# Attention scores of two heads issued alternately on the two row halves of TensorE, output projection moved to another PSUM tile, step order rewritten

### What does this kernel compute?

```python
def _L1_gnn_ref(seq_inputs, Wq, bq, Wk, bk, Wv, bv, Wf, bf, graph_mask):
    q = _heads(seq_inputs @ Wq + bq)
    k = _heads(seq_inputs @ Wk + bk)
    v = _heads(seq_inputs @ Wv + bv)
    scores = jnp.einsum('bhqd,bhkd->bhqk', q, k) / np.sqrt(HEAD_SIZE)
    bias = jnp.where(graph_mask, 0.0, NEG)[:, None]
    probs = jax.nn.softmax(scores + bias, axis=-1)
    ctx = jnp.einsum('bhqk,bhkd->bhqd', probs, v)
    ctx = ctx.transpose(0, 2, 1, 3).reshape(seq_inputs.shape[0], seq_inputs.shape[1], H)
    return ctx @ Wf + bf
...
x = _layernorm(x + _L0_gnn_ref(x, adj, ...), axis=-1)
x = _layernorm(x + _L1_gnn_ref(x, ..., adj), axis=-1)
x = _layernorm(x + _L2_gnn_ref(x, adj, ...), axis=-1)
x = _layernorm(x + _L3_gnn_ref(x, adj, ...), axis=-1)
```

### What was edited?

The two score calls of a pair of heads become one, which issues the two mask matmuls and then the twelve score matmuls alternately for the even and the odd head. The score signal counts pairs. A pair is issued when both banks of ps_b are free. The output projection accumulates in ps_t and no longer in ps_h. The order of the work is rewritten on TensorE, ScalarE and VectorE, with projections cut into parts between the heads' operations. The mask is negated on ScalarE and no longer on VectorE. The last attention step, which leads into layer 2, is reordered in the same manner, with the gate ahead of the relative scores.

```diff
-                def score(g, h):
+                def score_pair(g, j):
...
-                    pe.wait_ge(pt_lo_ready.sem, pt_lo_ready.at(g, h - 1))
-                    r = (h % 2) * DH
-                    nc.tensor.matmul(ps_b[:, h % 2, :], ident_bf[:, :],
-                                     neg_mask[g.p][:, :, :].rearrange("p t k -> p (t k)"), start=True, stop=False,
-                                     skip_group_check=True)
+                    pe.wait_ge(pt_lo_ready.sem, pt_lo_ready.at(g, 2 * j))
+                    for i in range(2):
+                        nc.tensor.matmul(ps_b[:, i, :], ident_bf[:, :],
+                                         neg_mask[g.p][:, :, :].rearrange("p t k -> p (t k)"), start=True, stop=False,
+                                         skip_group_check=True)
                     for t in range(NT):
-                        dst = ps_b[:, h % 2, t * N:(t + 1) * N]
-                        for i, (q_part, k_part) in enumerate(((0, 0), (0, 1), (1, 0))):
-                            last = nc.tensor.matmul(dst, qT[g.p][r:r + DH, q_part, h // 2, t * P:(t + 1) * P],
-                                                    kT[g.p][r:r + DH, k_part, h // 2, :], start=False,
-                                                    stop=(i == 2), skip_group_check=True)
+                        for q_part, k_part in ((0, 0), (0, 1), (1, 0)):
+                            for i in range(2):
+                                r = i * DH
+                                last = nc.tensor.matmul(ps_b[:, i, t * N:(t + 1) * N],
+                                                        qT[g.p][r:r + DH, q_part, j, t * P:(t + 1) * P],
+                                                        kT[g.p][r:r + DH, k_part, j, :], start=False,
+                                                        stop=(q_part == 1), skip_group_check=True)
                     last.then_inc(s_ready.sem, 1)
...
                 def transpose_att(g):
                     pe.wait_ge(att_ready.sem, att_ready.at(g))
+                    pe.wait_ge(y_ready.sem, y_ready.at(g.prev()))
                     transpose_tiles(att_flat).then_inc(attT_ready.sem, 1)
...
+                    project_part(slot_of[ATT, WF], att_hi, att_lo, t, k, True, ps_t)
...
                 def att_step(g):   # TensorE
                     n, b, ahead = g.next(), g.prev(), g.next().next()
+                    finish = is_att(b)
+                    project_q(n, (0,))
+                    transpose_probs(g, 0)
+                    project_q(n, (1,))
+                    transpose_probs(g, 1)
+                    project_q(n, (2,))
+                    if finish:
+                        transpose_att(b)
+                    attend(g, 0)
+                    score_pair(g, 1)
+                    project_k(n, (0, 1, 2))
+                    transpose_probs(g, 2)
+                    attend(g, 1)
+                    transpose_probs(g, 3)
...
+                    transpose_x(ahead)
+                    project_v(n, 0, 0)
+                    attend(g, 2)
+                    project_v(n, 0, 1)
+                    score_pair(g, 2)
+                    project_v(n, 0, 2)
+                    attend(g, 3)
...
+                        project_out(b, 0, 0)
+                    project_v(n, 1, 0)
...
+                        project_out(b, 0, 1)
+                    transpose_probs(g, 4)
+                    project_v(n, 1, 1)
+                    transpose_probs(g, 5)
...
+                        project_out(b, 0, 2)
+                    project_v(n, 1, 2)
...
+                        project_out(b, 1, 0)
+                    score_pair(n, 0)
...
+                        project_out(b, 1, 1)
+                    attend(g, 4)
...
+                        project_out(b, 1, 2)
+                    attend(g, 5)
...
                 def att_step(g):   # ScalarE, the order after
                     exp_scores(g, 1); load_mask(n); keep_probsT_hi(g, 0); keep_probsT_hi(g, 1); keep_q(n)
                     att_split_hi(b); negate_mask(n); normalise_apply(b.prev()); exp_scores(g, 2); exp_scores(g, 3)
                     keep_probsT_hi(g, 2); keep_probsT_hi(g, 3); split_hi(ahead); exp_scores(g, 4); exp_scores(g, 5)
                     keep_probsT_hi(g, 4); keep_probsT_hi(g, 5); keep_v_hi(n); exp_scores(n, 0)
...
                 def att_step(g):   # VectorE, the order after
                     att_divide(b); keep_probsT_lo(g, 0); keep_probsT_lo(g, 1); max_scores(g, 2); max_scores(g, 3)
                     att_split_lo(b); keep_k(n); keep_probsT_lo(g, 2); keep_probsT_lo(g, 3); split_lo(ahead)
                     max_scores(g, 4); max_scores(g, 5); keep_probsT_lo(g, 4); keep_probsT_lo(g, 5); keep_v_lo(n)
                     max_scores(n, 0); max_scores(n, 1); add_residual(b); normalise_rows(b)
```

More of the change, by code:

```diff
@@ L254, in add_bias, with project_part @@
             return nc.tensor.matmul(dst, pick_row[:, which, :], bias_row[:, layer % 2, :], start=False, stop=True, **kw)
-        def project_part(w, hi, lo, t, k, more):
-            dst = ps_h[:, t, 0:C]
+        def project_part(w, hi, lo, t, k, more, ps=None):
+            dst = (ps_h if ps is None else ps)[:, t, 0:C]
             x_part, x_rest = hi[:, k, t * P:(t + 1) * P], lo[:, k, t * P:(t + 1) * P]
@@ L424, in residual_graph_layers @@
         v_ready = Signal(sem("v_ready"), B, (ATT,))
-        s_ready = Signal(sem("s_ready"), B, (ATT,), MH)
+        s_ready = Signal(sem("s_ready"), B, (ATT,), MH // 2)
         max_ready = Signal(sem("max_ready"), B, (ATT,), MH)
@@ L861, in project_T, with project_q @@
                     return last
-                def project_q(g):
-                    project_T(g, slot_of[ATT, WQ], range(KC)).then_inc(q_ps_ready.sem, 1)
+                def project_q(g, chunks):
+                    if 0 in chunks:
+                        pe.wait_ge(lo_ready.sem, lo_ready.at(g))
+                        pe.wait_ge(v_ready.sem, v_ready.at(g.prev()))
+                        pe.wait_ge(k_ready.sem, k_ready.at(g.prev()))
+                    last = project_T(g, slot_of[ATT, WQ], chunks)
+                    if KC - 1 in chunks:
+                        last.then_inc(q_ps_ready.sem, 1)
                 def project_k(g, chunks):
@@ L871, in project_k, with project_v @@
                         last.then_inc(k_ps_ready.sem, 1)
-                def project_v(g):
-                    project(slot_of[ATT, WV], x_hi[:, g.p], x_lo[:, g.p], g.layer, bias=0)\
-                        .then_inc(v_ps_ready.sem, 1)
-                def score(g, h):
-                    if h == 0:
+                def project_v(g, t, k):
+                    if t == 0 and k == 0:
+                        pe.wait_ge(k_ready.sem, k_ready.at(g))
+                    project_part(slot_of[ATT, WV], x_hi[:, g.p], x_lo[:, g.p], t, k, True)
+                    if k == KC - 1:
+                        last = add_bias(ps_h[:, t, 0:C], g.layer, 0)
+                        if t == NT - 1:
+                            last.then_inc(v_ps_ready.sem, 1)
+                def score_pair(g, j):
+                    if j == 0:
                         pe.wait_ge(q_split.sem, q_split.at(g))
@@ L918, in transpose_att, with project_out @@
                     pe.wait_ge(att_ready.sem, att_ready.at(g))
+                    pe.wait_ge(y_ready.sem, y_ready.at(g.prev()))
                     transpose_tiles(att_flat).then_inc(attT_ready.sem, 1)
-                def project_out(g, t):
-                    if t == 0:
+                def project_out(g, t, k):
+                    if t == 0 and k == 0:
                         pe.wait_ge(attlo_ready.sem, attlo_ready.at(g))
-                    project(slot_of[ATT, WF], att_hi, att_lo, g.layer, t, bias=1).then_inc(out_ready.sem, 1)
+                    project_part(slot_of[ATT, WF], att_hi, att_lo, t, k, True, ps_t)
+                    if k == KC - 1:
+                        add_bias(ps_t[:, t, 0:C], g.layer, 1).then_inc(out_ready.sem, 1)
@@ L926, in att_step, with project_out_all @@
+                def project_out_all(g):
+                    for t in range(NT):
+                        for k in range(KC):
+                            project_out(g, t, k)
                 def att_step(g):
                     n, b, ahead = g.next(), g.prev(), g.next().next()
[L928 to L954, removed]
@@ new lines, in att_step @@
+                    transpose_probs(g, 3)
+                    if finish:
+                        pe.wait_ge(attlo_ready.sem, attlo_ready.at(b))
+                    transpose_x(ahead)
[5 more added lines that the diff above has]
+                    attend(g, 3)
+                    if finish:
+                        pe.wait_ge(lo_ready.sem, lo_ready.at(ahead))
+                        project_out(b, 0, 0)
@@ L980, in gat_to_att @@
                             pe.wait_ge(gate_t_ready.sem, gate_t_ready.at(g))
-                            project_v(n)
```

(134 more changed lines are left out.)

### What did one profiled run look like?

How to read it: one execution, slowest core, us unless ns; L and a number is a source line. 1 busy time by engine, 2 the same in 40 slices (tenths; PEclk the granted TensorE clock), 3 DMA queues, 4 the chain that set the end, 5 groups by cost and what they waited for, 6 DMA issues and landing times.

```text
span 2525.8 us, 72179 instructions
## 1 busy us (share of the span) xinstructions
PE 2410.6 (95%) x26720; PEld 1880.9 (74%) x26816; DVE 2057.7 (81%) x3693; ACT 1418.9 (56%) x2571; POOL 1374.8 (54%) x1329
## 2 busy tenths in 40 slices
PE   6899999996999999999999889999999999999996
PEld 4687887874767777777777577887787787887884
DVE  4999999995666666666666599999999999999997
ACT  3566666653545454545445465666666666666664
POOL 2577676774222323232323156777676777676776
PEclk9999999998999999999999999999999999999997
DMA  1222222221211111111111122222222222222221
GB/s 61 94 73 74 73 80 80 78 75 34 79 41 47 52 42 56 41 58 40 58 40 58 41 93 62 79 73 75 71 80 80 81 74 73 74 80 80 78 74 53
DMA packets 149888, 167.74 MB, mean 66 GB/s; under 512 B 45222, under 2 KB 149808, under 8 KB 149808
## 3 DMA queue, kind: packets, MB, share of 16 engines
q1 hardware_dynamic: 114992, 158.25, 19.7%
q10 hardware_dynamic: 34816, 8.40, 1.5%
HBM read 115.09 MB, written 50.33 MB: 65 GB/s over the span
## 4 chain that ended last, share of the span: by engine, by line
PE 73%; DVE 2%; issue 1%; POOL 1%; ACT 0%; ACTq 0%; POOLq 0%; DVEq 0%
PE ps_h L858 7%; PE ps_o L780 7%; PE ps_b L756 7%; PE ps_b L890 6%; PE ps_t L276 5%; PE ps_h L260 5%; PE ps_h L261 5%; PE ps_h L262 5%; PE ps_b L899 4%; PE ps_o L771 4%; PE ps_t L716 3%; PE ps_o L911 3%; PE ps_h L247 2%; PE ps_h L254 2%; PE ps_h L248 2%; PE ps_h L249 2%
## 5 line engine op out<-in xcount | busy, mean ns | idle before, releaser
L1353 DVE SCALAR_TENSOR_TENSOR buf_a<-ps_b,mask 128x512 f16<-128x512 f32 x1152 | 766.1, 683 | 52.2 <-PE ps_b L756 44.5
L780 PEld LDWEIGHTS ps_o<-buf_b,buf_a 128*128 128x128 f16 x9216 | 414.8, 98 | 85.6 <-DVE buf_a L1353 3.5
L780 PE MATMUL ps_o<-buf_b,buf_a 128*128 128x66 f16 x9216 | 451.8, 193 | 3.1 <-DVE buf_a L1353 3.1
L756 PE MATMUL ps_b<-s_parts,pick 128*128 128x256 f16 x2304 | 441.4, 274 | 3.3 <-DVE buf_a L1353 3.2
L260 PE MATMUL ps_h<-w_hi,x_hi 128*128 128x384 f16 x1152 | 377.3, 328 | 7.6 <-DVE x_lo L1326 5.6
L262 PE MATMUL ps_h<-w_hi,x_lo 128*128 128x384 f16 x1152 | 377.8, 328 | 0.0
L261 PE MATMUL ps_h<-w_lo,x_hi 128*128 128x384 f16 x1152 | 377.6, 328 | 0.0
L1205 ACT ACTIVATE probsT<-ps_b 128x512 f16<-128x512 f32 x192 | 114.7, 597 | 311.5 <-PE ps_b L899 311.4
L756 PEld LDWEIGHTS ps_b<-s_parts,pick 128*128 128x128 f16 x2304 | 203.5, 98 | 78.6 <-DVE buf_a L1353 4.2
L1063 ACT ACTIVATE x_hi<-ps_t 128x768 f16<-128x768 f32 x128 | 103.8, 811 | 191.6 <-PE ps_t L276 191.6
L1660 POOL TENSOR_TENSOR buf_b<-buf_g,buf_b 128x792 f16<-128x792 f32 x96 | 158.1, 1647 | 97.4 <-ACT buf_b L1107 97.4
(11 more groups left out here) (125 smaller groups left out, 5858.1 us busy)
## 6 DMA issues: line engine op xcount, KB each, us to landing
x_kept<-x_out SPq DMA_DIRECT2D x96, 384.0 KB, 2.5
x_in<-x_kept SPq DMA_DIRECT2D x96, 384.0 KB, 3.4
x_res<-x_kept SPq DMA_DIRECT2D x96, 384.0 KB, 3.2
x_in<-in_x SPq DMA_DIRECT2D x32, 384.0 KB, 3.4
x_res<-in_x SPq DMA_DIRECT2D x32, 384.0 KB, 3.2
out_x<-x_out SPq DMA_DIRECT2D x32, 384.0 KB, 2.4
mask<-in_adjT ACTq DMA_DIRECT2D x96, 64.0 KB, 1.9
pick<-s_parts SPq DMA_DIRECT2D x192, 6.0 KB
```

What stands on the lines that cost most here:

```text
L756: last = nc.tensor.matmul(ps_b[:, h % 2, m * N:(m + 1) * N], pick[:, g.p, h, m * P:(m + 1) * P], s_parts[:, g.p, :], start=True, stop=True)
L780: last = nc.tensor.matmul(sums[:, t, h % HALF].rearrange("p r e -> p (r e)"), w_att[:, h % NW, m, t * P:(t + 1) * P], vals[g.p][:, r, m, h ...
L1353: nc.vector.scalar_tensor_tensor(w_att[:, h % NW], ps_b[:, h % 2, :].rearrange("p (m n) -> p m n", m=NT), 0.0, mask[:, g.p], op0=ALU.is_lt ...
```

### How long did it take before?

| what | value |
|---|---|
| time, median of 3 runs | 2527.8 us |
| the profiled execution's own time | 2527.57 us |
| its span in the trace | 2525.8 us |
| TensorE matmul (PE) busy | 2410.6 us, 95% of the span |
| TensorE weight load (PEld) busy | 1880.9 us, 74% |
| VectorE (DVE) busy | 2057.7 us, 81% |
| ScalarE (ACT) busy | 1418.9 us, 56% |
| GpSimd (POOL) busy | 1374.8 us, 54% |
| PE's share of the chain that ended last | 73% |

### What was predicted before the run?

The prediction took TensorE to bound layer 1. From 2528 us it subtracted 82 for overlap and smaller gaps and added 14 for new waits and the layer's ends, giving 2460 us, between 2432 and 2505.

### What happened to the run time?

Change in run time: -1.1%.

The changed kernel takes 2499.1 us (median of four runs, 2498.0 to 2501.7) against 2527.9 us; the ratio is 0.9886, 95% interval 0.9869 to 0.9904. It is 28.8 us faster, where 68 were forecast. The profiled execution took 2499.15 us, its span is 2497.3 us.

What follows compares the result with a forecast made beforehand.

Steps and rivals of the forecast that it cites:

- TensorE bounds layer 1: Layer 1: TensorE is the bound, 196.6 of 200 us busy; only its column time and gaps count if fed.
- a step before the change as 25.0 us: Layer 1: six input transposes belong to a step and 96 ran in 400 us, so a step takes 25.0 us.
- The two halves overlap, 2.0 us a step: Score matmuls, 64 rows each: alternate issue lets two halves run side by side, saving between nothing and 2.0 us a step.
- fewer changes between half-height and full-height matmuls save 0.6 us: Around a head's scores: a gap of about 0.2 us, now once per pair, saves 0.6 us a step.
- up to 2.6 us a step and 82 us in all: Layer 1: overlap and smaller gaps together save up to 2.6 us a step, 82 us over 32 steps.
- Three rounds of maximum, exponential, transposes and copies: Attention step: three successive rounds, estimated 6 us each, take 18 of some 23 us, filled by projections.
- I take back 0.4 us a step for new waits: Layer 1: new waits cost 0.4 us a step, plus a little at the layer's ends; 14 us added in the sum.
- The named way to slower: Layer 1: no overlap, only 0.6 us saved, three rounds idle TensorE over 1 us a step: about 2543 us; slower 0.11.

### Why the forecast had the direction and mechanism, but over twice the gain

**Main cause.** The change gains by running the score matmuls of two heads on the two halves of the array, and gives more than half of that back by a new wait of TensorE for the next graph's input. With the halves' overlap taken out (a full-height mask matmul between the heads) and all else as changed, the kernel took 2559.2 us, 60 us more than the changed kernel's 2499.1 us and 33 us more than the kernel before. With the input load freed by a later store, the same kernel without overlap took 2523.8 us, within 0.2% of the kernel before (ratio 0.9991, interval 0.9982 to 1.0001), and with overlap 2440.1 us. So alternating the heads is worth 83.8 us where TensorE is never short of input; this holds the overlap and two passages less per pair between score matmuls and full-height ones. The late load takes 59 us back in the changed kernel (35 us without the overlap), and the rest of the reordering makes, in sum, no difference that these runs can tell from zero.

**TensorE bounds layer 1: right, once it is fed.** With the load freed it is busy 199.91 of 200 us, and 0.23 us more in each pair of heads, from issuing the score matmuls head by head, made the kernel 24.3 us slower (96 pairs, 22 us). The forecast took a step before the change as 25.0 us; by the distance of its score matmuls it was 25.3, which moved little.

**The two halves overlap, 2.0 us a step, and fewer changes between half-height and full-height matmuls save 0.6 us: right, size included.** The forecast said up to 2.6 us a step and 82 us in all. Twelve score matmuls took 0.83 us, as six had, so the overlap saves 0.65 us a pair, 2.0 us a step. At each passage between score matmuls and full-height ones about 0.1 us is lost: with the heads parted, the second head's mask matmul starts 0.76 us after the first of six score matmuls that need 0.65 at their pace, and the next score matmul starts 0.32 us after a mask matmul that needs 0.21. A pair has two passages less, 0.6 us a step. In all, with the load freed, the steady step is 22.4 to 22.7 us with the heads alternating and 25.0 to 25.3 with the heads parted, 2.6 us more, and the kernel 83.8 us longer. The Trainium skill's page "TensorE: Matmul & The Clock Gate", section "Part 3: Packing small matmuls — row/col tiling", has matmuls on distinct row groups run concurrently; the trace agrees, with twelve in the 0.83 us of six. The Trainium skill's page "TensorEngine Tiling (Array Packing)", section "Key Properties", says that a change of tiling mode drains TensorE; the trace agrees in so far as about 0.1 us is lost at each such passage.

**Three rounds of maximum, exponential, transposes and copies fit into the step: right.** With the load freed TensorE is idle 0.09 of 200 us in the steady steps, so it waits there neither for VectorE nor for ScalarE.

**"I take back 0.4 us a step for new waits": the step that failed.** The term was 14 us with the layer's two ends, and had been thought of as waits for VectorE and ScalarE in the three rounds. TensorE waited 49.8 us in layer 1, 1.6 us a step, all of it for the input's load, and freeing that load was worth 59 us. The forecast followed the three compute engines' new orders and left out the transfer queue, whose program the diff does not touch. That queue sends a store and then the load, the store waits for ScalarE's normalisation, and the new ScalarE order puts that behind three other pieces of work, while TensorE's new order asks for the load sooner: 12.6 us from the load's start to its use became 3.3 us, which is the transfer itself (3.4 us in the median from issue to landing). With the normalisation alone put back ahead of these pieces the kernel took 2451.8 us. The measured 2499.1 us still lies inside the forecast's range of 2432 to 2505 us, near its slow end, but by the range's width and not by a wait that the forecast had named.

**Why the load cost more than its counted waits.** The waits add to 49.8 us; with the load freed, 30 steps of layer 1 were 62.4 us shorter. In 26 steps TensorE lost about 0.2 us more than the counted wait, 5.4 us in all, because the count begins only at the end of the last matmul's record. Four steps lost 7.2 us more, each with a stretch at the lower granted clock, 1.2 GHz. In the longest the load also stood behind weight loads: TensorE idled 7.6 us, the clock fell and stayed low for the first matmuls behind the wait, and the step took 31.9 us against about 24.2. Two of the others had waits of 2.4 and 2.0 us for the load. The fourth had a wait of 2.0 us for VectorE, which the kernel with the load freed has too, without a fall of the clock. Behind the other waits, of up to 1.9 us, the clock stayed at 2.4 GHz in the steady steps.

**The named way to slower, no overlap and over 1 us of idle TensorE a step, about 2543 us: it did not come.** The halves do overlap. TensorE did idle 1.6 us a step, but for the load and not for the three rounds. With the overlap taken out and the load late the kernel measured 2559.2 us, so the overlap alone kept the change a gain.

**What stays open.** Only the sum of the reordering's other parts was measured, so single gains and losses in it could cancel. Behind layer 1 the kernel with the load freed is about 4 us slower than the changed kernel, which was not traced.

### What carries over to other kernels?

When a diff reorders the compute engines, walk the transfer queues as well, though their program is unchanged: for each load, find what stands ahead of it in its queue, which engine's work that waits for, and whether that work moved later or the load's use moved earlier. Keep loads off the back of stores that wait for the same step's results. To price an overlap of two row halves, part the streams by a full-height matmul; issuing one stream after the other did not undo it here.

### What did the runs show of the hardware that was not expected?

Issued as six matmuls of the lower rows and then six of the upper rows, with nothing between, the twelve still took 1.06 us and not 1.48: a second train began 0.01 us behind the third start of the first. The records do not name the head, but the sum does not come out otherwise. On one half, six score matmuls start 0.11 us apart. If no upper-row matmul started before the last lower-row one, the twelfth would start at least 10 x 0.11 = 1.1 us after the first; it started 0.79 us after it. So, as long as each half keeps that pace, matmuls of the upper rows started ahead of lower-row ones that had been issued earlier. Strict alternation was still better, 0.83 us.
